# A fused perceiver layer on one core: split denominator matmuls, small steps on other engines, a new order

## The edit

The softmax denominators of the latent attention are now summed in two halves of 64 columns, each read with two free dimensions, where 128 columns were read with three. Adding epsilon to the variance, the scale of the gate, and the last residual addition go from DVE to POOL; rounding the normalised input and scaling the result of the last matmul go from DVE to ACT. PSUM banks are assigned anew. The loads of the MLP weights come later in the SP queue, and the first pair's transposed context comes first. Every engine has a new `step`, and explicit lists for the filling and the emptying of the pipeline in place of the plain loop. Many waits move accordingly.

```diff
 def latent_values(p):
-    for t in range(2):
-        for b in range(2):
-            for j in range(4):
-                mm = pe.matmul(pv_banks(b)[quarter(j), P:2 * P], one_block[half(b), HD * (1 - t):HD * (1 - t) + QUARTER],
-                               prob_h[half(b), j, :, :, t, :].rearrange("p n c q -> p c n q"),
-                               start=(t == 0), stop=(t == 1), skip_group_check=True)
+    for c in range(DC):
+        for t in range(2):
+            for b in range(2):
+                for j in range(4):
+                    mm = pe.matmul(pv_banks(b)[quarter(j), P + c * HALF:P + (c + 1) * HALF],
+                                   one_block[half(b), HD * (1 - t):HD * (1 - t) + QUARTER], prob_h[half(b), j, :, c, t, :],
+                                   start=(t == 0), stop=(t == 1), skip_group_check=True)
 # VectorE
 def norm_stats(n, p, src):
-    dve.wait_ge(s[f"mean_made{n}"], due(p))
-    dve.tensor_scalar(var_eps[n][:], mean_var[n][:, 1:2], EPS, None, ALU.add).then_inc(s[f"var_made{n}"], 1)
-def quantise(p):
+def scale_xn3(p):
...
-    dve.tensor_scalar(xn3[:], xn3[:], rxs[:], MAGIC, ALU.mult, ALU.add).then_inc(s["xq_rounded"], 1)
+def clip_xq(p):
     dve.wait_ge(s["xq_rounded"], due(p))
     dve.tensor_scalar(xq[:], xn3[:], MAGIC, QMAX, ALU.subtract, ALU.min).then_inc(s["xq_made"], 1)
-def gate_scale(p):
-    dve.tensor_scalar(cg[:], xs[:], gscale_half[:], None, ALU.mult).then_inc(s["cg_made"], 1)
-def mlp_add(p):
-    dve.scalar_tensor_tensor(out=y_sb[p % 2][:], in0=bank(1)[:, 0:D], scalar=sd[:], in1=x2[p % 2][:],
-                             op0=ALU.mult, op1=ALU.add).then_inc(s["y_made"], 1)
 # ScalarE
+def round_xn3(p):
+    act.activation(xn3[:], xn3[:], ACT.Copy, scale=rxs[:], bias=MAGIC).then_inc(s["xq_rounded"], 1)
+def scale_down_out(p):
+    act.activation(y_sb[p % 2][:], bank(1)[:, 0:D], ACT.Copy, scale=sd[:]).then_inc(s["y_scaled"], 1)
 # GpSimd
-def root(n):
+def root(n, p):
+    pool.tensor_scalar(var_eps[n][:], mean_var[n][:, 1:2], EPS, None, ALU.add).then_inc(s[f"var_made{n}"], 1)
+    pool.wait_ge(s[f"var_made{n}"], due(p))
     pool.tensor_tensor(rstd[n][:], var_eps[n][:], minus_half[:], ALU.pow).then_inc(s[f"rstd_made{n}"], 1)
+def gate_scale(p):
+    pool.tensor_scalar(cg[:], xs[:], gscale_half[:], None, ALU.mult).then_inc(s["cg_made"], 1)
+def mlp_add(p):
+    pool.tensor_tensor(y_sb[p % 2][:], y_sb[p % 2][:], x2[p % 2][:], ALU.add).then_inc(s["y_made"], 1)
 # SyncE, the first loads
-load_x_ln(0); load_consts(0); load_wqk(0); load_ctx0(0)
-load_ctx1(0); load_wv(0); load_x_ln(1); load_rows0(0)
-load_rows1(0); load_rows2(0); load_mixed(0); load_last(0)
-load_x_res(0); load_ctx0(1); load_weights(0); load_ctx1(1)
-load_x_ln(2); load_rows0(1); load_rows1(1); load_rows2(1)
-load_mixed(1); load_gate_up(0); load_ctx0(2); load_ctx1(2)
-load_x_ln(3); load_last(1); load_x_res(1); load_down(0)
+load_ctx0(0); load_x_ln(0); load_ctx1(0); load_wqk(0)
+load_consts(0); load_rows1(0); load_wv(0); load_rows0(0)
+load_ctx1(1); load_rows2(0); load_x_ln(1); load_ctx0(1)
+load_rows0(1); load_mixed(0); load_weights(0); load_rows1(1)
+load_x_ln(2); load_x_res(0); load_ctx0(2); load_last(0)
+load_rows2(1); load_ctx1(2); load_rows1(2); load_rows0(2)
+load_x_ln(3); load_mixed(1); load_last(1); load_rows2(2)
+load_gate_up(0); load_x_res(1); load_ctx0(3); load_ctx1(3)
...
 # TensorE, the end of its order (the plain loop ran on to t = 30)
+gather_latent_max(15); turn_xq(14); gate_1(14); gate_0(14)
+latent_values(15); turn_hq(13); up_0(14); up_1(14)
+down(13); latent_out(15); turn_xq(15); gate_1(15)
+up_0(15); gate_0(15); turn_hq(14); up_1(15)
+down(14); turn_hq(15); down(15)
```

More of the change, by code:

```diff
@@ L401, in keys @@
                     pe.wait_ge(s["wqk_in"], 32)
-                if p == 3:
-                    pe.wait_ge(s["wscale2_made"], 1)
-                project_t(bank(2)[:, 0:D], wk_sb, xn1_t, "k_mm")
+                project_t(bank(1)[:, 0:D], wq_sb, xn1_t, "q_mm")
+            @each_pair
+            def keys(p):
+                if p >= 3:
+                    pe.wait_ge(s["q2_made"], due(p - 3))
+                if p < 4:
+                    pe.wait_ge(s["xn1_t_made"], due(p))
+                project_t(bank(4)[:, 0:D], wk_sb, xn1_t, "k_mm")
             @each_pair
@@ L450, in values0 @@
                 pe.wait_ge(s[f"rows_in0{p % 2}"], due_half(p, 32))
-                sum_values(bank(7), p, 0, start=False, stop=False)
+                sum_values(bank(5), p, 0, start=False, stop=p == 2)
             @each_pair
@@ L455, in values1 @@
                 pe.wait_ge(s[f"rows_in1{p % 2}"], due_half(p, 32))
-                sum_values(bank(7), p, 1, start=False, stop=True)
+                sum_values(bank(5), p, 1, start=False, stop=p not in (0, 1, 2, 12))
             @each_pair
@@ L487, in turn_xn2 @@
             def turn_xn2(p):
+                if p < 2:
+                    pe.wait_ge(s["exp_done"], due(p + 2))
+                if 11 <= p < 13:
+                    pe.wait_ge(s["exp_done"], due(p + 2))
                 pe.wait_ge(s["xn2_made"], due(p))
@@ L521, in latent_scores @@
                     pe.wait_ge(s["consts_made"], 3)
-                banks = (bank(6), bank(4))
+                banks = (bank(6), bank(7))
                 for g in range(4):
@@ L660, in step @@
-                cross_out(t - 10)
-                turn_hq(t - 14)
-                latent_keys_values(t - 11)
-                latent_values(t - 12)
-                if t == 11:
-                    sum_down(0)
-            for t in range(8, 31):
-                step(t)
+                queries(t - 4)
+                up_0(t - 9)
+                up_1(t - 9)
+                cross_out(t - 6)
+                down(t - 10)
+                latent_out(t - 8)
+                latent_scores(t - 7)
@@ new lines, in step @@
+                scores0(t - 4)
+                values3(t - 5)
+                scores1(t - 4)
+                values2(t - 5)
+                gather_max(t - 4)
+                gather_latent_max(t - 7)
+                values0(t - 5)
+                values1(t - 5)
+                add_sums(t - 4)
+                turn_xn2(t - 6)
+                turn_xq(t - 8)
+                new_values(t - 4)
+                turn_xn1(t - 3)
+                latents(t - 6)
+                gate_1(t - 8)
+                latent_queries(t - 6)
@@ new lines, in step @@
+                gate_0(t - 8)
+                latent_keys_values(t - 6)
+                latent_values(t - 7)
+                turn_o1(t - 5)
+                turn_hq(t - 9)
+                keys(t - 3)
+            turn_xn1(0); queries(0); new_values(0); keys(0)
+            scores0(0); scores1(0); gather_max(0); turn_xn1(1)
+            keys(1); values2(0); add_sums(0); queries(1)
+            scores0(1); scores1(1); values1(0); gather_max(1)
+            new_values(1); values0(0); turn_xn1(2); values3(0)
@@ new lines, in _ @@
+            queries(2); turn_o1(0); keys(2); add_sums(1)
+            cross_out(0); scores0(2); scores1(2); values2(1)
+            gather_max(2); values0(1); values1(1); values3(1)
+            turn_xn2(0); new_values(2); turn_xn1(3); turn_o1(1)
+            latents(0); add_sums(2); latent_queries(0); latent_keys_values(0)
+            cross_out(1); keys(3); latent_scores(0); queries(3)
+            sum_gate_up(0); scores0(3); values2(2); scores1(3)
+            values1(2); gather_latent_max(0); gather_max(3); values3(2)
@@ new lines, in _ @@
+            values0(2); turn_xn2(1); new_values(3); latents(1)
+            add_sums(3); latent_queries(1); turn_xn1(4); latent_keys_values(1)
+            latent_values(0); turn_o1(2); keys(4); cross_out(2)
+            queries(4); latent_out(0); sum_down(0); latent_scores(1)
+            scores0(4); scores1(4); values2(3); values3(3)
+            gather_max(4); gather_latent_max(1); values0(3); values1(3)
+            add_sums(4); turn_xn2(2); turn_xq(0); new_values(4)
+            turn_xn1(5); latents(2); gate_1(0); latent_queries(2)
@@ new lines, in _ @@
+            gate_0(0); latent_keys_values(2); latent_values(1); turn_o1(3)
+            keys(5)
+            for t in range(9, 16):
+                step(t)
+            queries(12); up_0(7); up_1(7); cross_out(10)
+            down(6); latent_out(8); latent_scores(9); scores0(12)
+            values3(11); scores1(12); values2(11); gather_max(12)
+            gather_latent_max(9); values0(11); values1(11); add_sums(12)
+            turn_xn2(10); turn_xq(8); new_values(12); turn_xn1(13)
+            latents(10); gate_1(8); latent_queries(10); gate_0(8)
@@ new lines, in _ @@
+            latent_keys_values(10); latent_values(9); keys(13); turn_o1(11)
+            up_0(8); turn_hq(7); queries(13); up_1(8)
+            cross_out(11); latent_out(9); down(7); latent_scores(10)
+            scores0(13); scores1(13); gather_latent_max(10); values2(12)
+            gather_max(13); values0(12); values1(12); values3(12)
```

(181 more changed lines are left out.)

454 lines of the change are left out of this document (258 added, 196 removed).

## The program it belongs to

```python
# 1: cross attention, single head; keys and values are the raw context and the projected queries' rows
q, kn, vn = ln(x) @ wq.T, ln(x) @ wk.T, ln(x) @ wv.T
k, v = concat([ctx, kn]), concat([ctx, vn])              # 1665 keys
x = x + softmax(q @ k.T / 16) @ v @ wo.T
# 2: latent attention, 16 heads of 16, causal
c = ln(x) @ W_dkv.T                                       # 64 latents
k, v = heads(c @ W_uk.T), heads(c @ W_uv.T)
x = x + concat(softmax(mask(heads(ln(x) @ W_q.T) @ k.T) / 4) @ v) @ W_o.T + b
# 3: gated MLP, weights rounded to -1, 0, 1 and activations to 8-bit steps
def qlinear(x, w):
    ws = mean(abs(w)) + EPS;  wq = clip(round(w / ws), -1, 1)
    xs = max(abs(x), -1) / 127 + EPS;  xq = clip(round(x / xs), -128, 127)
    return xq @ wq.T * xs * ws
x = x + qlinear(silu(qlinear(ln(x), w_gate)) * qlinear(ln(x), w_up), w_down)
```

## The kernel as it stood

| | |
|---|---|
| median of 3 runs | 499.28 us (498.35 to 502.78) |
| the profiled execution's own time | 498.87 us |
| span of the profile | 497.1 us |
| PE busy | 427.4 us (86%), 7812 instructions |
| DVE busy | 340.4 us (68%), 731 instructions |
| ACT, POOL busy | 180.0 us (36%), 166.9 us (34%) |
| DMA | 119.81 MB, mean 241 GB/s |
| chain that ended last | PE 72%, DMA 7%, SP queue 7%, DVE 6%, issue 5% |

### Its profile

One profiled execution on the slowest core, in us unless ns is written; L12 is line 12 of the kernel. 1 busy time (PEld: TensorE's weight loads), 2 busy tenths in 40 slices (PEclk: granted clock), 3 DMA queues, 4 the chain that ended last, 5 costly groups with the idle time before them and its releaser, 6 DMA issues.

```text
span 497.1 us, 17710 instructions
## 1 busy us (share of the span) xinstructions
PE 427.4 (86%) x7812; PEld 286.4 (58%) x7812; DVE 340.4 (68%) x731; ACT 180.0 (36%) x443; POOL 166.9 (34%) x220
## 2 busy tenths in 40 slices
PE   4669099898999999989799999999999999959643
PEld 3244056484757575756657576858585857646321
DVE  0313154276787877868687878888887888987973
ACT  2111315050616162515335252626161616324321
POOL 2101071534261606043252525252525232452220
PEclk9977679999999999999999999999999999997777
DMA  8996939988878888767778796969596953000000
GB/s 295 380 381 226 392 96 386 366 297 314 299 267 297 279 281 292 260 222 241 264 255 307 246 327 212 354 220 366 197 352 213 363 202 119 12 13 3 13 11 21
DMA packets 49308, 119.81 MB, mean 241 GB/s; under 512 B 4560, under 2 KB 31696, under 8 KB 48848
## 3 DMA queue, kind: packets, MB, share of 16 engines
q1 hardware_dynamic: 49232, 118.69, 68.1%
HBM read 116.57 MB, written 2.10 MB: 239 GB/s over the span
## 4 chain that ended last, share of the span: by engine, by line
PE 72%; DMA 7%; SPq 7%; DVE 6%; issue 5%; ACT 1%; POOL 1%; DVEq 0%; POOLq 0%
PE PS L369 16%; PE PS L358 15%; PE PS L351 8%; PE PS L345 7%; PE PS L375 6%; DMA ctx_t_sb<-in_ctx_new 5%; PE PS L533 3%; DMA last_sb<-in_ctx_last 2%; PE PS L616 2%; PE PS L561 2%; PE PS L339 2%; PE PS L566 2%; SPq L236 2%; PE PS L609 2%; DVE o_t L798 1%
## 5 line engine op out<-in xcount | busy, mean ns | idle before, releaser
L358 PE MATMUL PS<-ctx_t_sb,q_t 128*32 128x417 f32 x1024 | 99.1, 535 | 6.7 <-DMA ctx_t_sb<-in_ctx_new 5.2
L193 POOL TENSOR_TENSOR k_heads<-k_t,consts_sb 128x512 f32<-128x512 f32 x32 | 32.6, 1039 | 129.6 <-ACT k_t L1025 129.6
L358 PEld LDWEIGHTS PS<-ctx_t_sb,q_t 128*32 128x32 f32 x1024 | 34.0, 113 | 64.0 <-issue 52.3
L998 ACT ACTIVATE prob<-PS,minus_max 128x417 f32<-128x417 f32 x64 | 38.0, 607 | 86.3 <-DVE minus_max L709 86.3
L1118 POOL TENSOR_TENSOR rstd<-var_eps,minus_half 128x1 f32<-128x1 f32 x48 | 28.3, 590 | 95.6 <-DVE var_eps L677 95.6
L369 PE MATMUL PS<-rows_sb,prob_t 128*32 128x256 f32 x1024 | 58.9, 380 | 0.0
L1061 ACT ACTIVATE hidden<-hidden,numbers 128x1024 f32<-128x1024 f32 x16 | 18.4, 1148 | 106.2 <-DVE numbers L874 106.2
L369 PEld LDWEIGHTS PS<-rows_sb,prob_t 128*32 128x32 f32 x1024 | 38.1, 110 | 13.2
L681 DVE STREAM_TRANSPOSE prob_t<-prob 128x640 f32<-128x640 f32 (+1 forms) x32 | 33.1, 1035 | 18.2 <-ACT prob L998 18.2
L1121 POOL TENSOR_SCALAR xn<-x,mean_var,rstd 128x256 f32<-128x256 f32 x32 | 39.7, 1246 | 0.3
L798 DVE RECIPROCAL o_t<-PS 128x256 f32<-128x256 f32 x16 | 28.1, 1757 | 11.3 <-PE PS L566 11.3
(11 more groups left out here) (133 smaller groups left out, 916.5 us busy)
## 6 DMA issues: line engine op xcount, KB each, us to landing
rows_sb<-in_ctx_rows SPq DMA_DIRECT2D x64, 512.0 KB, 7.2
ctx_t_sb<-in_ctx_old SPq DMA_DIRECT2D x32, 834.0 KB, 9.4
ctx_t_sb<-in_ctx_new SPq DMA_DIRECT2D x32, 770.0 KB, 10.8
rows_end_sb<-in_ctx_rows SPq DMA_DIRECT2D x32, 512.0 KB, 5.2
x_ln<-in_x SPq DMA_DIRECT2D x16, 128.0 KB, 11.1
mixed_sb<-in_ctx_tail SPq DMA_DIRECT2D x32, 64.0 KB, 4.9
last_sb<-in_ctx_last SPq DMA_DIRECT2D x32, 64.0 KB, 9.5
x_res<-in_x SPq DMA_DIRECT2D x16, 128.0 KB, 7.3
```

The lines of the kernel that those rows point to most:

```text
L193: return eng.tensor_tensor(dst, src.rearrange("p (b k) -> p b k", b=2).unsqueeze(2).to_broadcast([P, 2, GH, HALF]), head_rows.unsqueeze(1) ...
L358: mm = pe.matmul(bank(i)[quarter(g), 0:SLOTS], q_t[:, d, quarter(i)], ctx_t_sb[p % 2][b][:, g, d, :], start=(d == 0), stop=(d == DC - 1))
L998: ins = act.activation(prob[:, i, 1:1 + SLOTS], bank(i)[:, 0:SLOTS], ACT.Exp, bias=minus_max[:, i:i + 1], scale=1.0 / D ** 0.5, accum_out= ...
```

## Measured

The kernel now needs 2.2% more time.

| | before | after |
|---|---|---|
| median | 500.43 us (498.35 to 502.78, 4 runs) | 517.36 us (508.31 to 524.80, 4 runs) |
| ratio, 95% interval | 1 | 1.0224 (1.0123 to 1.0325) |
| span of the profile | 497.1 us | 522.2 us |
| instructions of PE, DVE, POOL | 7812, 731, 220 | 8324, 635, 300 |
| busy time of PE, DVE, POOL | 427.4, 340.4, 166.9 us | 443.4, 317.6, 195.2 us |

The kernel became slower, by 1.2 to 3.3%; 485 us was predicted. The ratio compares fast runs alone and so leaves out two slow ones of the kernel after, 522.49 us and the profiled 524.80 us, which are over 1.5% above its fastest, so that its trace shows the upper end of what the change costs.

A forecast was written before the change was run, and what follows sets the result against it. Limits assumed: data while filling, PE in the steady part, a chain between engines while emptying. Terms +2, -9, -6, -2 and +1 us sum to -14 us: 485 us, range 471 to 497 us (8 times in 10).

The forecast's parts named there:

- "+2 us" for the denominators: Latent attention's denominators on PE: 1024 records like those of the values take 15.5 us against 13.3, so +2 us.
- No more than +-2 us in the steady part from the new order: Steady part, where PE is busy for 62.53 of 63 us: the new order changes the time by at most +-2 us.
- The rival that the prediction named: Steady part: PE waits 1.5 us for steps now on ACT or POOL in about 14 steps, 506 us; slower by over 1%: 0.11.
- -9 us at the start: Pipeline filling: most of the wait for the MLP weights goes, as the second and third pair's context comes first; -9 us.
- -6 us and -2 us in the emptying: Pipeline emptying: DVE sheds steps over some four pairs, -6 us; lists interleaving the last pairs better, perhaps -2 us.
- +1 us for hops: Pipeline emptying: the last pair's own chain gains hops between engines, +1 us.

## Review

### Why the prediction was wrong

The prediction was 485 us, 14 us under the kernel before. It came out 17 us over it by the medians (517.36 against 500.43 us), 11 us by the ratio of 1.0224.

**The main cause: TensorE waits for its own instructions.** Splitting the latent denominators from 16 matmuls of 128 columns into 32 of 64 gives 64 more instructions per pair (a weight load and a matmul record for each of two passes). They stand right behind the latent values, 128 instructions that are just as short. TensorE's instructions arrive by DMA in packets of 16,384 bytes, a block of 256 instructions. With the split, a block can be used up in 1.6 us, and the next packet is not there: TensorE stood still seven times for 2.8 to 4.2 us in the steady part of the trace (from the fourth pair's cross scores to the last pair's), and each time 3.4 or 6.8 us at the lower clock (1.2 instead of 2.4 GHz) came with it. All these waits stand at the beginning of a block and ended 1.3 to 1.5 us after a packet had landed. With the old denominators put back and all the rest of the change kept, the kernel took 483.27 us instead of 517.36; with the new denominators alone put into the kernel before, it took 525.39 instead of 498.94. In the steady part of these four kernels, which lasts 312.4 to 352.0 us, 302.2 to 303.6 us are left without such waits and what the lower clock cost.

How much of this comes from the place of the new instructions, and how much from their number, is less clear. As many added instructions per pair behind long matmuls (the old denominators, and the four matmuls of the cross sums issued five times over) cost 21.7 us, 504.99 against 483.27. Moving the denominators or the values away from the dense run shortened the waits at blocks from 27.1 to 12.3 and 19.8 us, but other waits and longer steps took the gain back: 512.52 and 524.02 us.

**The failed step: "+2 us" for the denominators.** The prediction priced the added matmuls by their own busy time, 15.5 us against 13.3 for the whole run. As busy time that was near: it rose from 13.3 to 16.9 us, and the work left in the steady part did not grow. What it put at nothing was the supply of the added instructions: alone in the kernel before, the same edit cost 26 us. The trace of before already had the sign, 5.0 us of idle time at just this line, two waits in the middle of the loop (waits of PE before: what ended them, total, times, longest):

```profile
PE PS L566 <- issue: 5.0, 2, 2.5
```

No other engine and no data can hold up a loop inside which nothing waits for a semaphore. The prediction read the row and used only its busy time.

**"No more than +-2 us in the steady part from the new order."** The new order itself was harmless: with the old denominators the steady part took 312.4 us, against 315.8 before. A step without a wait, from one pair's cross scores to the next pair's, took 25.1 us at best in the changed kernel, against 25.4 to 25.8 us in most steps before. The rival that the prediction named, TensorE waiting for steps that moved to ScalarE or GpSimd in the steady part, with 506 us, gave the right side for a wrong reason: gaps in TensorE's work that do not stand at the beginning of a block add up to 0.6 us there in the changed kernel's trace.

**"-9 us at the start."** Right in its cause, and a little small. The fourth pair's cross scores began at 79.3 us instead of 91.7, so the new order of loads and of the filling gained 12.4 us; no run separates the two. TensorE's wait ahead of the sum over the gate and up weights shrank from 12.2 to 1.5 us (waits of PE, before and after):

```profile
PE PS L625 <- issue: 12.2, 1, 12.2
```

```profile
PE PS L675 <- ACT w_up_q L1137: 1.5, 1, 1.5
```

The load of these weights is still in the chain of the changed kernel (start, length, what), but TensorE is busy for 8.73 of these 9.88 us.

```profile
64.69 9.88 DMA w_raw<-in_w_up
```

**"-6 us and -2 us in the emptying, +1 us for hops."** Wrong: nothing was gained. From the end of the last pair's cross scores to the end the kernel before took 89.5 us, the changed one with the old denominators 89.5 us too. Windows of that stretch, before and then changed with the old denominators (length, then busy PE, weight loads, DVE, ACT, POOL, clock, DMA, GB/s):

```profile
407.60:497.10 89.50, 61.92 (x1196) 41.73 (x1188) 68.58 (x144) 32.49 (x61) 24.79 (x36) 0.85 0.09 27
```

```profile
391.60:481.10 89.50, 63.96 (x1208) 42.95 (x1196) 62.10 (x125) 37.45 (x71) 32.12 (x53) 0.83 0.12 40
```

VectorE lost 6.5 us of busy time, much as forecast. But its busy time did not bound this stretch, 68.58 of 89.50 us before; the chain through all engines did, and the moved steps are still in that chain, slower and with more hops. No run moved these steps back alone, so what they cost and what the new lists gained is not told apart. The chain of the changed kernel with the old denominators shows one turn of it (start, length, what):

```profile
441.66 0.48 ACT y_sb L1251
...
442.21 0.74 POOL y_sb L1428
...
443.04 0.44 DVE x L927
...
444.23 0.23 POOL var_eps L1343
444.46 0.07 issue
444.53 0.58 POOL rstd L1345
```

The scaling and the addition that VectorE did in one instruction of 0.48 us now take 0.48 us on ScalarE and 0.74 us on GpSimd, one after the other, and VectorE's next residual addition waits for them; the epsilon that took VectorE 0.15 us takes GpSimd 0.23. The prediction counted busy time of an engine as time of a chain.

**Luck in the sum.** With the old denominators put back the kernel took 483.27 us, close to the 485 us predicted for the whole change. That does not bear the other terms out: by the spans of the profiles this kernel gained 12.5 us in the filling, where 9 were forecast, 3.4 us in the steady part, where nothing was, and nothing in the emptying, where 7 were.

The terms as measured, on the two profiled executions, the changed one being the longest of its kernel: -12.4 us up to the fourth pair's scores, +36.2 us (352.0 against 315.8) from there to the last pair's, +1.4 us (90.9 against 89.5) to the end: +25.2 us, the difference of the spans, 522.2 and 497.1, but for rounding.

### What to carry to other kernels

When small matmuls are split further, count instructions as well as work. In the steady parts of the seven traces each of the 36 blocks of 256 TensorE instructions that were used up in less than 4 us ended in a wait, of 0.3 to 4.4 us; of 109 blocks of 4.0 to 6.2 us 30 did. In the changed kernel each of the seven long waits also came with the lower clock (1.2 GHz). That is not fixed by the length of the wait: with the new denominators alone in the kernel before, a wait of 2.3 us came with it and one of 3.4 us did not. An "issue" wait in the middle of a loop that waits for no semaphore is the sign; see whether such places repeat at one distance in instructions. And work that leaves a busy engine shortens a stretch only if that engine's busy time bounds it. If a chain across engines does, a move to a slower engine with one more hop can't be counted as a gain; here the stretch stayed at 89.5 us.

### What the hardware showed that was not expected

- TensorE's instruction packets are fetched hardly ahead, as far as these traces go: in the changed kernel the packets that ended the seven long waits started 2.5 to 7 us after TensorE had entered the block before, and TensorE went on 1.3 to 1.5 us after they had landed. The Trainium skill says, in "Advanced Engine Details and Errata", section "ISA Cache", that a line is 16 KB or 256 instructions and that there are only two lines; the distance of 256 in this trace agrees. The same section of the Trainium skill gives TensorE 128 KB, by estimate eight such lines. The measurement speaks against so many blocks kept ahead: 4 us of waiting stood behind a block of 1.6 us.
- The pace depends on what else moves, as far as the trace goes: from the beginning of a block of 1.6 to 1.7 us to that of the next it took 5.0 to 6.1 us while the DMA engines were busy with data, and 3.7 us (475.93 to 479.65 us) for a block of 1.8 us in the emptying, where they were nearly idle (share 0.01 in the window from 474 to 480 us). That data traffic delays the packets was not tried by itself.
- The places where blocks begin are fixed by the program, and the steps of the changed kernel are a little over four blocks long (8324 matmul records and as many weight loads in 16 pairs are 1040 per pair, and semaphore instructions come on top). So the dense run drifts across the beginnings of blocks: from the fourth pair on come three steps of 30 to 32 us, four of 25 to 26, three of 30 to 32 again, one of 26 and one of 32.
